# Waits for landing between the gathers of a sparse-coding kernel

### What is the reference?

```python
x = x + conv3x3_circular(groupnorm(x), weight)           # by FFT in the reference
x = x + omp_reconstruct(groupnorm(x), dictionary)        # 4x4 patches, 1024 values each

def omp_reconstruct(X, D):                               # D: 1024 x 512, columns normalised
    G = D.T @ D + 1e-5 * I
    h = h_bar = (D.T @ X).T                              # one row of 512 scores per patch
    for k in range(1, 6):                                # five atoms per patch
        index = argmax(abs(h) without the atoms taken)
        # Cholesky row from G[I, index]: k-1 single cells of G per patch
        # x_stack = solution of the triangular systems
        h = h_bar - x_stack @ G[I]                       # whole rows of G per patch
    return D @ coefficients
```

### What does the change do?

Two waits are added on POOL. Ahead of each step's gathers, `settle` waits for what the step before it in POOL's order gathered last: the rows of tile 3, or for k = 4 all cells. Inside the steps k = 3 (12 cells) and k = 4 (16 cells), the second half of the cells is gathered when the first half has landed.

```diff
@@ block.gpsimd
+            def settle(img, g, k):
+                if k < KMAX - 1:
+                    pool.wait_ge(row_loaded[g][T - 1], at(img, 16 * (KMAX - 1), 16 * (k + 1)))
+                else:
+                    pool.wait_ge(v_last[g], at(img, 16 * T * k, 16 * T * k))
+
             def gather(img, g, k):
                 if k > 0:
                     pool.wait_ge(cell_found[g], at(img, KMAX - 1, k))
                     for t in range(T):
+                        if t == T // 2 and k > 2:
+                            if k < KMAX - 1:
+                                pool.wait_ge(v_loaded[g], at(img, 16 * CELLS, 16 * (T * sum(range(k)) + t * k)))
+                            else:
+                                pool.wait_ge(v_last[g], at(img, 16 * T * k, 16 * t * k))
                         for j in range(k):
                             pool.indirect_dma_start(
...
+            gathered = []
...
                 for n, (back, g, k) in enumerate(UNITS):
                     if here[back]:
+                        if gathered:
+                            settle(*gathered[-1])
+                        gathered.append((i - back, g, k))
                         gather(i - back, g, k)
```

### What did one profiled run look like?

One profiled execution on the slowest core, in us unless ns is written; L12 is line 12 of the kernel. 1 busy time (PEld: TensorE's weight loads), 2 busy tenths in 40 slices (PEclk: granted clock), 3 DMA queues, 4 the chain that ended last, 5 costly groups with the idle time before them and its releaser, 6 DMA issues.

```text
span 3707.6 us, 32387 instructions
## 1 busy us (share of the span) xinstructions
PE 3306.5 (89%) x7952; PEld 1477.3 (40%) x7952; DVE 2672.7 (72%) x6852; ACT 2379.7 (64%) x3795; POOL 1890.9 (51%) x1861
## 2 busy tenths in 40 slices
PE   6897999999999999999999999999999999994625
PEld 2333444444444444444444444444444444442212
DVE  2025887868787787879787787878777786878861
ACT  3335676767767676667767676667757776565443
POOL 0014564665555564655556565655556465555541
PEclk8998999999999999999999999999999999997858
DMA  2314243433444244433544244434534344232312
GB/s 108 135 50 169 59 156 101 158 97 114 144 135 137 73 152 109 156 87 126 145 127 141 65 158 109 137 102 135 145 88 152 87 158 115 90 92 57 80 34 46
DMA packets 131020, 419.70 MB, mean 113 GB/s; under 512 B 55696, under 2 KB 55952, under 8 KB 106128
## 3 DMA queue, kind: packets, MB, share of 16 engines
q0 software_dynamic: 91136, 202.10, 21.7%
q1 hardware_dynamic: 39696, 215.53, 16.0%
HBM read 281.18 MB, written 136.31 MB: 113 GB/s over the span
## 4 chain that ended last, share of the span: by engine, by line
PE 31%; DVE 20%; POOL 20%; issue 11%; ACT 9%; DMA 6%; ACTq 0%; DVEq 0%; POOLq 0%; SPq 0%
POOL v L396 17%; PE gen_ps L818 13%; PE gen_ps L809 12%; PE conv_ps L847 5%; DVE u L735 5%; DMA u<-marked_rows,chosen 5%; DVE idx L633 4%; DVE top L616 3%; DVE ce L558 3%; DVE h L743 2%; ACT away L447 2%; POOL u L403 2%; ACT hot L454 2%; ACT score L523 2%; DMA y_rows<-rb 1%
## 5 line engine op out<-in xcount | busy, mean ns | idle before, releaser
L396 POOL DMA_INDIRECT v<-gram_rows,cell x1280 | 1300.5, 1016 | 1156.4 <-DVE cell L639 790.6
L847 PE MATMUL conv_ps<-xh,wc 128*128 128x512 f32 x3072 | 1346.7, 594 | 58.7 <-ACT xa L494 58.1
L809 PE MATMUL gen_ps<-ct,dt 128*128 128x512 f32 x2048 | 956.8, 620 | 61.0 <-ACT ct L437 32.8
L818 PE MATMUL gen_ps<-dn,z 128*128 128x512 f32 x2048 | 908.5, 600 | 35.8 <-ACT h L487 19.9
L847 PEld LDWEIGHTS conv_ps<-xh,wc 128*128 128x128 f32 x3072 | 575.9, 189 | 800.7 <-issue 800.1
L403 POOL DMA_INDIRECT u<-marked_rows,chosen x512 | 525.4, 1026 | 410.4 <-DVE chosen L643 259.5
L809 PEld LDWEIGHTS gen_ps<-ct,dt 128*128 128x128 f32 x2048 | 397.7, 199 | 539.1 <-issue 499.5
L818 PEld LDWEIGHTS gen_ps<-dn,z 128*128 128x128 f32 x2048 | 391.1, 192 | 519.4 <-issue 483.1
L616 DVE MAX8 top<-score 128x8 f32<-128x512 f32 x640 | 414.6, 689 | 249.7 <-ACT score L523 235.0
L735 DVE SCALAR_TENSOR_TENSOR u<-u,nl 128x512 f32<-128x512 f32 x768 | 529.8, 747 | 81.5 <-DMA u<-marked_rows,chosen 78.4
L523 ACT ACTIVATE score<-h 128x512 f32<-128x512 f32 x640 | 375.4, 602 | 254.0 <-DVE top L616 195.5
(11 more groups left out here) (96 smaller groups left out, 1542.4 us busy)
## 6 DMA issues: line engine op xcount, KB each, us to landing
xh<-x_skewed SPq DMA_DIRECT2D x128, 585.0 KB, 3.9
xa<-x_pairs SPq DMA_DIRECT2D x64, 1024.0 KB, 7.9
y_rows<-xa SPq DMA_DIRECT2D x64, 1024.0 KB, 11.0
y_rows<-rb POOLq DMA_DIRECT2D x64, 1024.0 KB, 8.7
v<-gram_rows,cell POOLq DMA_INDIRECT x1280, 2.4
u<-marked_rows,chosen POOLq DMA_INDIRECT x512, 5.5
dn<-atoms SPq DMA_DIRECT2D x1, 2048.0 KB, 8.0
gram_rows<-u SPq DMA_DIRECT2D x4, 256.0 KB, 2.0
```

Source lines behind the costliest of these rows:

```text
L396: pool.indirect_dma_start(v[:, g, k - 1, j, t:t + 1], None, cells, bass.IndirectOffsetOnAxis(ap=cell[:, g, k // (KMAX - 1), j, t:t + 1], a ...
L809: last = pe.matmul(to[:], dt_[:, a, d, :], ct[:, a, :], start=(a == 0), stop=(a == NA - 1))
L818: last = pe.matmul(to[:], z[:, t % 2, d // PATCH, d % PATCH, :], dn[:, d, :], start=(d == 0), stop=(d == ND - 1))
L847: last = pe.matmul(conv_ps[:, n], wc[:, m, :], xh[:, c % RING, n * CP + row:n * CP + row + CP, tap:tap + W], start=(m == 0), stop=(m == NT ...
```

### How fast was the old version?

| | |
|---|---|
| time, median of 3 runs (lowest to highest) | 3706.41 us (3703.46 to 3710.18) |
| the profiled execution's own time; its span | 3709.42 us; 3707.6 us |
| busy share of the span | PE 89%, DVE 72%, ACT 64%, POOL 51% |
| chain that ended last, by engine | PE 31%, DVE 20%, POOL 20%, issue 11%, ACT 9%, DMA 6% |
| the largest line of the chain | cell gathers, line 396: 17% |
| cell gathers, line 396 | 1280, 1300.5 us busy, 1016 ns each |
| row gathers, line 403 | 512, 525.4 us busy, 1026 ns each |
| idle time of POOL before line 396 | 1156.4 us, of which 790.6 us until the cells were found (line 639) |

### Did it help?

The edit cost 4.1% of the run time.

The changed kernel takes 3861.95 us (median of 9 runs, 3837.97 to 3877.87) against 3709.42 us of the kernel before (10 runs): a ratio of 1.0411, 95% interval 1.0386 to 1.0436, or 152.5 us more. The profiled execution took 3856.81 us, its span is 3855.0 us, 147.4 us above that of before. The direction was as forecast, the size twice the forecast one.

The account below looks back on a forecast made before the run. The prediction took POOL's gathers as the bounding chain: 4.8 plus 2.8 us make 7.6 us per period, 121 us over 16 images, counted as 97 us (upper) or 61 us (lower). It forecast 3785 us, range 3735 to 3835.

Parts of the forecast that it names:

- POOL's gathers lie on the path that sets the end, and nothing is saved: POOL's gathers, one every 1.24 us, lie on the chain setting the end; the change removes no work and adds waits.
- A wait for cells costs 1.2 us, four of them 4.8 us per period: Halves of both 12-cell steps and one 16-cell step, and the settling behind it: landing 2.4 less spacing 1.24 us each.
- The wait for rows ahead of the first 16-cell step costs 2.8 us: Step ahead of the 16 cells: waiting for rows costs 4.3 us, less 1.5 us slack, so 2.8 us reach the chain.
- Together 7.6 us per period: Cell waits of 4.8 us plus row wait of 2.8 us on POOL's chain; 121 us over 16 images.
- Four fifths of the periods: Share of the 121 us counted, from line 396's 39 us per image against some 48 us: 97 us, the upper estimate.
- The last of the four waits, 1.2 us in front of the add: Wait between the halves of a 12-cell step on POOL, counted at about 1.2 us like the other cell waits.
- The rival, slack elsewhere that swallows the delay: TensorE, 89% busy, already sets the period together with POOL's path; time stays at 3707 us; within 0.2% had chance 0.08.

### Why was the prediction right in direction and too small?

The main cause: of the 152.5 us, about half is what the waits hold up the gathers on the path, and the other half comes from one of these waits by a way that the prediction did not have. Between the halves of the 12-cell step that stands in front of the period's second output add, the wait makes the add start some 1.4 us later, at the moment when SyncE starts two stores of the convolution output. Add and stores then share the DMA engines from the start, the add lands late, and ACT, then PE, wait for it. The full change without this one wait took 3787.14 us, 78.1 us above before; this wait alone, without any other part of the change, cost 108.5 us; and with the stores held back until the add has landed, the change cost 88.2 us instead of 152.5.

Step by step:

- *POOL's gathers lie on the path that sets the end, and nothing is saved.* Right up to the rows of the 8-cell step behind the 16 cells; from there on, two ways were about equally long (see the share below). All twelve full periods that were measured became longer: 217.1 to 224.0 us where they had 209.4 to 211.7.
- *A wait for cells costs 1.2 us, four of them 4.8 us per period.* Right where they stand: 0.7, 1.2, 1.3 and 1.4 us, 4.7 us in all.
- *The wait for rows ahead of the first 16-cell step costs 2.8 us.* Nearly: 2.6 us where the step in front of it waits for the rows before, 0.8 us more where the 16 cells wait for that step's own rows, 3.3 us in all (that step itself became a little shorter).
- *Together 7.6 us per period.* 8.0 us by the same terms. The sum left out that rows can land sooner behind a wait: their median fell from 5.5 to 4.0 us, and 1.9 us came back between the step behind the 16 cells and the second 12-cell step, so that 6.1 us per period remained up to the add. With the waits between the steps alone the median was 4.8 us and 0.6 us came back; with those between the halves alone it was 6.1 us and 1.3 us were lost.
- *Four fifths of the periods.* Wrong. This factor was taken from the share of one line in the chain of the whole span. In the kernel before that chain held all 48 cells in four of the twelve periods and 36 in the other eight, where it left out the 12-cell step in front of the add: that alone makes five sixths. It did not mean that a fifth of the periods had slack, for the two ways were nearly equal: TensorE (PE) waited for the add 0 to 0.84 us in these periods. When the change made the way through the add longer, the chain took it in eleven of the twelve, and all twelve lost.
- *The last of the four waits, 1.2 us in front of the add, costs what it holds POOL up.* Here the prediction failed. It ended its sum at POOL. In the period that it read, the chain before already went from the step's last gather into the add (8.97 us) and from there into ACT and PE, and the prediction added the delay of the add without asking what the add would then run beside. Its landing went from 9.3 to 11.9 us on average, and 1.5 us more were lost behind it: 4.1 of the 10.1 us per period, and with the wait's own 1.4 us more than half of it. Most of the 1.5 us are TensorE's: the 16 matmuls behind its wait took 8.3 us on average instead of 7.2. These are the 75 us between the changed kernel and the same kernel without this wait.
- *The rival, slack elsewhere that swallows the delay.* It did not happen. TensorE waited 0 to 0.84 us for the add in the kernel before, so there was next to no slack to give at that place. The same balance is why an earlier add gains nothing: the kernel before with its stores held back took 3704.69 us, ratio 0.9995 (0.9986 to 1.0005).

Why the stores do not move with the add: SyncE issues them when ACT has copied the eighth convolution round out of PSUM, and that hangs on PE, DVE and ACT, not on the gathers in hand. They start 23.3 to 24.7 us after the first gather of the 12-cell step in either kernel, and the add follows that gather by 21.7 us before and 23.1 us after. The Trainium skill, "DMA: Bandwidth & Descriptors", section "Issuing engines are not separate DMA queues", says that DMAs of the scalar, sync or gpsimd engine run on the same 16 DMA engines and interleave, whichever engine started them. This case's traces agree: 9.2 us for the add when it has 2.1 us ahead of the stores, 10.7 to 11.6 us at 0.8 or 0.9 us, 12.9 to 13.4 us when both start together, and 8.8 us when the stores wait.

What stays open: why the parts do not add up (settling alone 66.5 us, halves alone 164.0 us, both 152.5 us). The traces show that settling changes the distance between add and stores from period to period, and that in the kernel with halves alone it is bad in every period: there the wait lengthens the step by 2.7 us, in the full change by 1.4 us. The trace of the full change shows what goes with this. In five of the twelve periods SyncE's load of image rows (585 KB) starts 6.5 us after the first gather of the step, while the first half of its cells lands; the second half then starts 3.6 to 3.8 us after the last gather of the first, and the add starts within 0.6 us of the stores. In the other seven the load starts at 7.9 us or later, the second half starts after 2.6 to 2.9 us, and in six of them the add is still 0.8 to 2.1 us ahead of the stores. With halves alone the load starts at 6.9 us in every period, and the second half after 4.0 to 4.4 us. No run moved that load, so it is not shown as the cause; with the one wait alone the second half starts after 3.8 to 5.0 us, with the load at 6.9 to 8.1 us.

### What carries over to other kernels?

Follow a delay past the engine that it is put on, to the next transfer on the chain, and ask which other transfer starts within two microseconds of it: a wait of 1.4 us cost some 5 us per period here because the add that it delayed met two stores on the DMA engines. Where a chain entered an engine that waited for next to nothing (0 to 0.84 us), a later arrival counted and an earlier one (by 0.6 us) did not. The share of a line in the chain of the whole span averages over periods that end by different ways, and where two ways are nearly equal it says little of what a delay to one of them costs; compare single periods.

### What did the runs show of the hardware?

A 1 MB accumulating add to HBM that took 8.8 us with no stores beside it took 13.4 us on average when two 1 MB stores from another queue started within 0.6 us of it, and 9.3 us when they started 2.1 us later: the order of starts within two microseconds was worth 4 us.

The late add also slowed TensorE afterwards. These are stretches behind the add of the kernel after (us, then busy us of PE, PEld, DVE, ACT and POOL, granted clock, share of the DMA engines, GB/s):

```profile
2107.60:2117.00 9.40, 8.17 (x19) 3.72 (x20) 7.44 (x15) 9.35 (x14) 1.89 (x2) 1.00 0.51 189
2327.30:2337.00 9.70, 9.06 (x15) 3.97 (x16) 7.42 (x15) 7.20 (x11) 0.00 (x0) 0.67 0.16 59
2337.00:2347.00 10.00, 10.00 (x25) 4.44 (x24) 5.14 (x17) 9.43 (x15) 0.99 (x1) 1.00 0.58 105
```

In the first, TensorE had idled 2.26 us for `rb`; the granted clock stayed at 1.00 (2.4 GHz) and its 16 matmuls took 7.10 us. In the second it had idled 5.80 us; the granted clock of the stretch was 0.67, between its two levels of 1.2 and 2.4 GHz, and the same matmuls took 9.96 us, before it was 1.00 again. The length of this one wait alone does not settle it: in another period 2.03 us of it were followed by 16 matmuls of 8.80 us, in a stretch with a granted clock of 0.82. The Trainium skill, "TensorE: Matmul & The Clock Gate", Part 1, says that the default state is throttled and that activity releases the throttle; the second stretch agrees. So the wait for the add was paid twice in seven of the twelve periods, once as idle time and once, with 1.7 to 2.9 us, as slower matmuls.
